# Adjacency and two-graph layers on one core: the first stage's Gram in two passes, its slots moved, folds of 64 columns

**Profiler page.** How to read it: one execution, slowest core, us unless ns; L and a number is a source line. 1 busy time by engine, 2 the same in 40 slices (tenths; PEclk the granted TensorE clock), 3 DMA queues, 4 the chain that set the end, 5 groups by cost and what they waited for, 6 DMA issues and landing times.

```text
span 1109.8 us, 19906 instructions
## 1 busy us (share of the span) xinstructions
PE 1014.9 (91%) x7368; PEld 588.4 (53%) x7388; DVE 797.9 (72%) x1733; ACT 559.3 (50%) x919; POOL 229.7 (21%) x239
## 2 busy tenths in 40 slices
PE   3898998667779999999999999999999999999994
PEld 1454555444535555655555555555555555565552
DVE  7878866999864567667676676767677676767756
ACT  7686775321145454555555454455545455554521
POOL 2554555000311211111121111111111111111100
PEclk9999999989789999999999999999999999999996
DMA  7333720000000002021120202112020210201002
GB/s 260 112 94 108 266 77 1 1 1 1 0 1 2 1 1 77 1 77 39 39 77 1 77 1 77 42 36 77 1 77 1 76 44 34 77 1 39 13 27 76
DMA packets 27908, 55.87 MB, mean 50 GB/s; under 512 B 1061, under 2 KB 1189, under 8 KB 27813
## 3 DMA queue, kind: packets, MB, share of 16 engines
q1 hardware_dynamic: 27812, 54.60, 14.4%
HBM read 37.81 MB, written 16.78 MB: 49 GB/s over the span
## 4 chain that ended last, share of the span: by engine, by line
PE 55%; issue 10%; POOL 2%; DVE 2%; ACT 2%; ACTq 0%; POOLq 0%
PE bank L1242 17%; PE bank L1243 17%; PE bank L1244 17%; PE bank L1492 2%; PE bank L1440 2%; POOL arena L403 1%; ACT arena L686 1%; POOL arena L427 1%; DVE xr L1207 0%; DVE arena L1089 0%; DVE arena L1110 0%; ACT arena L692 0%; ACT arena L545 0%; DVE arena L1185 0%; DVE arena L1161 0%
## 5 line engine op out<-in xcount | busy, mean ns | idle before, releaser
L1242 PE MATMUL bank<-arena 128*128 128x128 f16 (+2 forms) x832 | 195.1, 258 | 6.3 <-DVE arena L1089 3.5
L1243 PE MATMUL bank<-arena 128*128 128x128 f16 (+2 forms) x832 | 194.9, 258 | 0.0
L403 POOL TENSOR_TENSOR arena<-arena 128x512 f16<-128x512 f32 x64 | 79.4, 1241 | 554.4 <-ACT arena L545 491.0
L1244 PE MATMUL bank<-arena 128*128 128x128 f16 (+2 forms) x832 | 190.9, 258 | 0.0
L1089 DVE SCALAR_TENSOR_TENSOR arena<-bank,arena 128x512 f16<-128x512 f32 x128 | 87.9, 686 | 60.6 <-ACT arena L692 60.6
L692 ACT ACTIVATE arena<-bank 128x512 f16<-128x512 f32 x128 | 76.2, 596 | 103.1 <-PE bank L1244 103.0
L679 ACT ACTIVATE arena<-bank,bias_col,undo 128x512 f32<-128x512 f32 x64 | 49.7, 777 | 148.3 <-PE bank L1244 148.3
L1242 PEld LDWEIGHTS bank<-arena 128*128 128x128 f16 x832 | 81.7, 98 | 49.8 <-issue 10.7
L1243 PEld LDWEIGHTS bank<-arena 128*128 128x128 f16 x832 | 81.8, 98 | 35.7 <-issue 1.3
L1242 PE MATMUL bank<-wvo_hi,arena 128*128 128x512 f16 x256 | 97.5, 381 | 0.0
L1243 PE MATMUL bank<-wvo_lo,arena 128*128 128x512 f16 x256 | 97.5, 381 | 0.0
(11 more groups left out here) (259 smaller groups left out, 2244.4 us busy)
## 6 DMA issues: line engine op xcount, KB each, us to landing
xr<-in_x SPq DMA_DIRECT2D x31, 1024.0 KB, 5.4
out_x<-xr SPq DMA_DIRECT2D x15, 1024.0 KB, 4.3
xr<-in_x SPq DMA_DIRECT2D x2, 512.0 KB, 4.2
raw<-in_L_gnn_W_lang SPq DMA_DIRECT2D x1, 1024.0 KB, 7.8
raw<-in_L_gnn_W_grav SPq DMA_DIRECT2D x1, 1024.0 KB, 10.2
raw<-in_L_gnn_W_V SPq DMA_DIRECT2D x1, 1024.0 KB, 13.9
raw<-in_L_gnn_W_O SPq DMA_DIRECT2D x1, 1024.0 KB, 15.5
out_x<-xr SPq DMA_DIRECT2D x4, 256.0 KB, 2.1
```

What stands on the lines that cost most here:

```text
L403: gp.tensor_tensor(h_lo[j % 2], hf[j % 2], h_hi[j % 2], ALU.subtract).then_inc(hlo_ok, 1)
L1242: mm(out_, lh, rh, start=start, stop=False, **kw)
L1243: mm(out_, lh, rl_, start=False, stop=False, **kw)
L1244: return mm(out_, ll, rh, start=False, stop=stop, **kw)
```

**Old kernel.**

| what | before |
|---|---|
| median of three runs | 1113.17 us (1111.75 to 1114.04) |
| the profiled execution: its time, its span | 1111.95 us, 1109.8 us |
| PE busy over the span | 1014.9 us, 91% |
| DVE busy | 797.9 us, 72% |
| ACT busy | 559.3 us, 50% |
| POOL busy | 229.7 us, 21% |
| mean granted TensorE clock | 0.975 |

**Reference program.**

```python
# x: (64, 128, 512) fp32 = (B, L, N); adj (128, 128)
h = relu(layernorm(x))
# first layer: a graph over the N = 512 columns
xn = transpose(h, (2, 0, 1))                       # N, B, L
x_norm = xn / max(norm(xn, axis=-1), 1e-12)
mean_sim = einsum('nbl,mbl->nm', x_norm, x_norm) / B      # 512 x 512, symmetric
A = mean_sim kept at the k = 153 largest of each row, self left out, else 0
An = dinv[:, None] * A * dinv[None, :]             # dinv = rsqrt(A.sum(axis=0))
x = x + transpose(einsum('sd,sbl->dbl', An, xn @ adj) + bias)
# second layer, on relu(layernorm(x)) of each of the 64 tiles: two 128 x 128
# kernels (cosine and Gaussian), causal rows, mixed, times v, times W_O
```

**Patch.** The products of high and low parts are no longer made both ways. In each row block i the high x low product is made for all 512 columns, once: its part right of the diagonal goes into GRAM, and its part up to and with the diagonal into new PSUM areas (CROSS). After the last tile ScalarE copies the CROSS areas out, and fourteen fp32 products with the identity add their transposes to GRAM (on the diagonal the block and its transpose), before the rectification.

The Gram follows the broadcast by four slots instead of three, ScalarE rounds a tile one slot after VectorE normalised it, and there are five normalised tiles and six pairs of parts instead of four of each. ScalarE makes h two slots ahead instead of three, and its square one ahead instead of two. VectorE's statistics of the next step are spread anew over the slots, the chain's pieces stand ahead of a slot's statistics, and the variance and mean terms come at slots 6 and 7 instead of 4 and 6. GpSimd makes a low part ahead of the step's inverse deviations. The search's folds end in 64 columns instead of 128, with twice the matmuls, and the reduction reads 3 x 64 elements.

```diff
 LAG = 13
-GRAM_LAG = 3
+GRAM_LAG = 4
+XN_BUF = 5
+PART_BUF = 6
 RING = 16
...
 LOW_BITS = 16
+FOLD = 64
 LN_EPS = 1e-5
...
 hsq = [carve("one", N) for _ in range(4)]
-xn = [carve("one", N) for _ in range(4)]
-xn_hi = [carve("one", N // 2, F16) for _ in range(4)]
-xn_lo = [carve("one", N // 2, F16) for _ in range(4)]
+hsq_all = arena[:, RING * N:RING * N + 4 * N]
+xn = [carve("one", N) for _ in range(XN_BUF)]
+xn_hi = [carve("one", N // 2, F16) for _ in range(PART_BUF)]
+xn_lo = [carve("one", N // 2, F16) for _ in range(PART_BUF)]
 stats = carve("one", 6 * S1).rearrange("p (k s) -> p k s", s=6)
...
 GRAM = [bank[i][:, 0:N - P * i] for i in range(NC)]
+CROSS = [bank[1][:, N - P:N], bank[2][:, N - 2 * P:N], bank[3][:, N - 3 * P:N], bank[7][:, 0:N]]
+cross = [hsq_all[:, i * (i + 1) // 2 * P:(i + 1) * (i + 2) // 2 * P] for i in range(NC)]
 RB = [bank[4], bank[5]]
...
 rb_mm, xn_done, xhi_done, xlo_done = map(sem, ("rb_mm", "xn_done", "xhi_done", "xlo_done"))
-gram_done = sem("gram_done")
+gram_done, cross_ok, sim_full = sem("gram_done"), sem("cross_ok"), sem("sim_full")
 xn_free = sem("xn_free")
...
         pool.wait_ge(xn_free, q + 1)
-        gp.tensor_tensor(xn_lo[q % 4], xn[q % 4], xn_hi[q % 4], ALU.subtract).then_inc(xlo_done, 1)
+        gp.tensor_tensor(xn_lo[q % PART_BUF], xn[q % XN_BUF], xn_hi[q % PART_BUF], ALU.subtract).then_inc(xlo_done, 1)
...
             q = s * S1 + k - LAG
+            if 0 <= q < B:
+                low_part(q)
             if k == 5 and s + 1 < NS:
                 rstd_of(s + 1)
-            if 0 <= q < B:
-                low_part(q)
...
-    def back(q, j):
+    def back(q):
         act.wait_ge(xn_done, q + 1)
         act.wait_ge(xn_free, q + 1)
-        sc.copy(xn_hi[j % 4], xn[j % 4]).then_inc(xhi_done, 1)
-    def step1(s, ahead, slots):
+        sc.copy(xn_hi[q % PART_BUF], xn[q % XN_BUF]).then_inc(xhi_done, 1)
+    def step1(s):
         for k in range(S1):
-            if k in slots:
-                back(s * S1 + k - LAG, (k - LAG) % S1)
-            if k == 0 and slots:
+            n = s * S1 + k
+            if 0 <= n - LAG - 1 < B:
+                back(n - LAG - 1)
+            if k == 0 and 0 < s <= NS:
                 inverse_norm(s - 1)
-            if ahead and k < S1 - 3:
-                make_h_1(s, k + 3)
-            if ahead and k < S1 - 2:
-                square(s, k + 2)
-            if ahead > 1 and k == S1 - 2:
+            if k < S1 - 2 and s < NS:
+                make_h_1(s, k + 2)
+            if k < S1 - 1 and s < NS:
+                square(s, k + 1)
+            if k == S1 - 1 and s + 1 < NS:
                 make_h_1(s + 1, 0)
...
                 square(s + 1, 0)
-            if ahead > 1 and k == S1 - 1:
-                make_h_1(s + 1, 2)
-                square(s + 1, 1)
+            if s == NS and 0 < k <= 4:
+                if k == 1:
+                    act.wait_ge(w_in, 64)
+                sc.activation((t_hi + t_lo)[k - 1][:].rearrange("p c m -> p (c m)"),
+                              raw[k - 1][:].rearrange("p c m -> p (c m)"),
+                              ACT.Square, accum_out=w_sq[:, k - 1:k]).then_inc(wsq_ok, 1)
...
     square(0, 0)
-    make_h_1(0, 2)
-    square(0, 1)
-    step1(0, 2, ())
+    step1(0)
...
     sc.activation(gates[:, 1:2], SB[:, 1:2], ACT.Exp, scale=-2.0).then_inc(gate_e, 1)
-    step1(1, 2, range(LAG - S1, S1))
-    for s in range(2, NS - 1):
-        step1(s, 2, range(S1))
-    step1(NS - 1, 1, range(S1))
-    for k in range(S1):
-        back(NS * S1 + k - LAG, (k - LAG) % S1)
-        if k == 0:
-            inverse_norm(NS - 1)
-        if 0 < k <= 4:
-            if k == 1:
-                act.wait_ge(w_in, 64)
-            sc.activation((t_hi + t_lo)[k - 1][:].rearrange("p c m -> p (c m)"), raw[k - 1][:].rearrange("p c m -> p (c m)"),
-                          ACT.Square, accum_out=w_sq[:, k - 1:k]).then_inc(wsq_ok, 1)
-    for k in range(LAG - S1):
-        back((NS + 1) * S1 + k - LAG, (k - LAG) % S1)
+    for s in range(1, NS + 2):
+        step1(s)
...
     for i in range(NC):
-        act.wait_ge(gram_done, i + 1)
+        act.wait_ge(gram_done, min(i + 2, NC))
+        sc.copy(cross[i], CROSS[i]).then_inc(cross_ok, 1)
+    for i in range(NC):
+        act.wait_ge(sim_full, i + 1)
         sc.activation(sim[:, i, i * P:N], GRAM[i], ACT.Relu,
...
         dve.wait_ge(rb_mm, q + 1)
-        if q >= 4:
-            dve.wait_ge(xlo_done, q - 3)
-            dve.wait_ge(xhi_done, q - 3)
-        ve.scalar_tensor_tensor(out=xn[j % 4], in0=h_tile(q), scalar=XN_SCALE * SS_SCALE ** 0.5,
+        if q >= XN_BUF:
+            dve.wait_ge(xlo_done, q - XN_BUF + 1)
+            dve.wait_ge(xhi_done, q - XN_BUF + 1)
+        ve.scalar_tensor_tensor(out=xn[q % XN_BUF], in0=h_tile(q), scalar=XN_SCALE * SS_SCALE ** 0.5,
                                 in1=RB[j % 2][:], op0=ALU.mult, op1=ALU.mult).then_inc(xn_done, 1)
...
-    at_slot = ((0,), (1,), (2, 3), (4, 5), (6, 7), (), (), ())
+    at_slot = ((0, 1), (), (2,), (), (3, 4), (5, 6), (7,), ())
...
             if k in slots:
-                normalise(q, (k - LAG) % S1)
+                normalise(q, q)
             if k == 1 and slots:
                 refine(s - 1)
-            if ahead and k == S1 - 2:
-                x_nmr(s + 1)
+            if k == 2 and slots:
+                high_part_r(s - 1)
+            if k == 3 and slots:
+                lower_parts_r(s - 1)
             if ahead:
...
                     x_stats(s + 1, t)
-            if k == 2 and slots:
-                high_part_r(s - 1)
-            if ahead:
                 for t in at_slot[k]:
                     x_aggr(s + 1, t)
-            if k == 3 and slots:
-                lower_parts_r(s - 1)
-            if ahead and k == S1 - 4:
+            if ahead and k == S1 - 2:
                 x_var(s + 1)
+            if ahead and k == S1 - 1:
+                x_nmr(s + 1)
...
         q = (NS + 1) * S1 + k - LAG
-        normalise(q, (k - LAG) % S1)
+        normalise(q, q)
     dve.wait_ge(s_nmr, NS)
...
             dve.wait_ge(folded, rounds + i + 1)
-            ve.tensor_reduce(count[:, 0:c], SB[:, 0:c * P].rearrange("p (c m) -> p c m", c=c), X,
+            ve.tensor_reduce(count[:, 0:c], SB[:, 0:c * FOLD].rearrange("p (c m) -> p c m", c=c), X,
                              ALU.add).then_inc(search, 1)
...
-    pe.sem_inc(xn_free, 4)
+    pe.sem_inc(xn_free, PART_BUF)
     pe.wait_ge(c_step, 7)
...
         pe.wait_ge(xlo_done, q + 1)
-        hi, lo = xn_hi[j % 4], xn_lo[j % 4]
+        if start:
+            pe.wait_ge(gate_e, 2)
+        hi, lo = xn_hi[q % PART_BUF], xn_lo[q % PART_BUF]
         for i in range(NC):
-            if i and stop:
+            own, diag_end = hi[:, i * P:(i + 1) * P], (i + 1) * P
+            last = mm(GRAM[i], own, hi[:, i * P:N], start=start and i == 0, stop=stop, skip_group_check=True)
+            if i < NC - 1:
+                last = mm(GRAM[i][:, P:], own, lo[:, diag_end:N], start=False, stop=stop, skip_group_check=True)
+            last = mm(CROSS[i], own, lo[:, 0:diag_end], start=start, stop=stop, skip_group_check=True)
+            if stop:
                 last.then_inc(gram_done, 1)
-            last = split_product(GRAM[i], (hi[:, i * P:(i + 1) * P], lo[:, i * P:(i + 1) * P]),
-                                 (hi[:, i * P:N], lo[:, i * P:N]), start, stop)
-        last.then_inc(gram_done if stop else xn_free, 1)
+        if not stop:
+            last.then_inc(xn_free, 1)
...
+    pe.wait_ge(cross_ok, NC)
+    for i in range(NC):
+        for c in range(i, NC):
+            at = slice((c - i) * P, (c - i + 1) * P)
+            last = mm(GRAM[i][:, at], cross[c][:, i * P:(i + 1) * P], ident[:], start=False, stop=c > i,
+                      skip_group_check=True)
+            if c == i:
+                last = mm(GRAM[i][:, at], ident[:], cross[c][:, i * P:(i + 1) * P], start=False, stop=True,
+                          skip_group_check=True)
+        last.then_inc(sim_full, 1)
     pe.wait_ge(upper, NC)
...
             pe.wait_ge(masked, (NC - 1) * i + c + 1)
-            for p in range(NC):
-                last = mm(SB[:, c * P:(c + 1) * P], ident_b[:], compared[:, c, p * P:(p + 1) * P], start=(p == 0),
-                          stop=(p == NC - 1))
+            for at in range(0, N, FOLD):
+                last = mm(SB[:, c * FOLD:(c + 1) * FOLD], ident_b[:], compared[:, c, at:at + FOLD],
+                          start=(at == 0), stop=(at == N - FOLD))
         last.then_inc(folded, 1)
```

**After the run.** Run time went up by 1.6%.

The change makes the kernel slower: 1130.29 us median (1129.16 to 1130.68, four runs) against 1112.82 us (four runs) of the kernel before, a ratio of 1.0155 with a 95% interval of 1.0137 to 1.0173. All times here are medians of fast runs: one of the four runs with TensorE kept busy took 1236.19 us at a mean granted clock of 0.841 and is left out of its median.

What follows compares the result with a forecast made beforehand. The prediction took TensorE to bound the first stage, VectorE after the change. Full steps 10, plus last tiles 4, minus the end's addition 4, plus folds 5 gave 15 us off 1113.2: 1098 us, between 1090 and 1107.

Steps and rivals of the forecast that it cites:

- TensorE bounds the first stage: First stage: TensorE, busy 17.9 of every 20 us, bounds it, closely followed by VectorE at 16.9, plus one stall a step.
- a step of 18.4 us: First stage after the change: VectorE becomes the bound, its 16.9 busy us and its waits making a step 18.4 us.
- the 10 us forecast for six steps: First stage: six full steps at 18.4 us instead of 20 were to give 10 us.
- TensorE's one wait a step: First stage: about 2 us a step waiting for the inverse-norm chain's last piece, which should go.
- VectorE's wait at the mean terms: First stage, L751: with variances finished one slot ahead instead of two, 0.7 us a step becomes perhaps 1.2.
- the strongest way to a slower kernel: Step's seam: ScalarE's stall for late terms replaces the removed one; with folds gaining nothing, 1117 us; slower given 0.04.
- The last 24 tiles: End of the first stage, without statistics: TensorE's, giving 24 x 0.21 = 5 us, of which 4 were counted.
- The addition of the lower blocks at the end: After the last tile: four copies and fourteen fp32 products, 2.5 us, with last copy and handovers costing 4 us.
- The folds of 64 columns: Search: reduction from 552 ns to about 350, 30 rounds giving 6 us, of which 5 were counted.

**Why the prediction was wrong.**

The kernel was forecast to go from 1113 to 1098 us and went to 1130 us. The main cause of the loss is the new place of the layernorm terms. VectorE finishes the variances at slot 6 and the mean terms at slot 7 of each step of eight tiles, where it finished them at 4 and 6, so ScalarE can't begin the next step's h in time: it waits 3.6 us a step instead of 0.8. With VectorE's statistics, these terms and GpSimd's inverse deviations put back to their slots, and nothing else, the changed kernel took 1109.5 us, 20.8 us less, and its step fell from 23.9 to 20.2 us.

**The step that failed: that TensorE bounds the first stage.** The prediction read it from 17.9 busy us of 20, took 1.7 us a step off TensorE's work, and then let VectorE's 16.9 busy us and its waits set a step of 18.4 us. Busy time set the step neither before nor after. In the trace of before, two engines hand each other the whole step, and TensorE is in neither hand:

```profile
74.08 1.11 DVE L751 SCALAR_TENSOR_TENSOR nmr_all<-arena,rstd_all 128x8 f32<-128x8 f32 x1 [0.67 <-POOL rstd_all L378]
...
75.33 1.52 ACT L469 ACTIVATE arena<-xr,nmr_all,rstd_all 128x512 f32<-128x512 f32 x2 [0.83 <-DVE nmr_all L751]
...
79.86 0.31 ACT L486 ACTIVATE arena<-arena 128x128 f32<-128x128 f32 x1
...
80.20 0.80 DVE L763 TENSOR_TENSOR arena<-arena 128x128 f32<-128x128 f32 x1 [0.22 <-ACT arena L486]
...
94.29 1.11 DVE L751 SCALAR_TENSOR_TENSOR nmr_all<-arena,rstd_all 128x8 f32<-128x8 f32 x1 [0.67 <-POOL rstd_all L378]
```

The mean terms (L751) release ScalarE at 75.33; it works without a pause until the exponential of the inverse norms ends at 80.17; that releases the refinement (L763) at 80.20, and VectorE then works without a pause, but for the 0.67 us wait for GpSimd's power, until it has the next mean terms at 95.40. ScalarE starts again at 95.54, 20.21 us after 75.33. VectorE reaches the refinement only 0.22 us before ScalarE is ready, so the handover is a close one. With the Gram in two passes as the only change TensorE was busy 16.7 us in a step instead of 18.2, VectorE waited 0.88 us for the exponential instead of 0.22, and the step stayed at 20.2 us (20.4 in the mean of five); the kernel took 1115.0 us against 1112.5. So the 10 us forecast for six steps weren't there to be had from TensorE's columns.

**The price of the late terms was put on the wrong engine.** The prediction had TensorE's one wait a step, for the last piece of the inverse-norm chain, go away, and VectorE's wait at the mean terms grow from 0.7 to 1.2 us. Both happened, the second to just 1.22 us. But the lateness is paid by ScalarE and handed on. TensorE then waits 2.7 and 1.9 us for the first two squares of the step, VectorE 3.8 us for a broadcast that TensorE's order puts behind them. As the strongest way to a slower kernel the prediction did name this stall, ScalarE wanting the terms just as VectorE gets them. It let it merely replace the old one, at no net cost, and came to 1117 us with folds that gain nothing (leaving out the gain of 4 us that it had counted for the last tiles). The stall cost 3.7 us a step.

**The stall has two prices, and the second wasn't foreseen.** For some 6 us from its second wait on TensorE runs at the lower of its two levels, 1.2 GHz (a granted clock of 0.50 there, 0.86 in the mean of the step): the Gram there takes 2.7 us instead of the 1.4 of later slots, and the broadcast comes late by the difference. When TensorE was given small matmuls to do in its waits, the clock stayed at 1.00 and the step fell from 23.9 to 21.6 us, the kernel from 1130.3 to 1119.6. The same 21.6 us showed in a step at clock 1.00 when the Gram alone was put back to three products (1122.9 us). So of the 3.7 us by which a step grew, 1.4 are the chain through the late terms and 2.3 the lower clock that its waits bring. With the late terms alone in the kernel before, the two are 1.0 us in a step at clock 1.00 and 2.7 us together in one at 0.93. The Trainium skill's page "TensorE: Matmul & The Clock Gate", section "What's actually happening", has the array's clock set by how busy it has been; the traces agree, with 0.86 a step with the waits and 1.00 with them filled.

**ScalarE's shorter lead may take part; its share isn't shown.** The prediction gave it no price. It isn't needed for a loss: with the late terms alone in the kernel before, ScalarE's lead untouched, the kernel took 1124.1 us against 1112.4. With h three slots ahead and squares two again in the changed kernel, and the terms still late, one run took 1117.5 us and a step about 21.6 us instead of 23.9. But in that run the mean terms also took 0.17 us instead of 1.11, as no subtraction of GpSimd ran beside them, and no run separates the two. With the terms early the short lead made nothing slower (20.2 us a step).

**The tail was mis-sized.** The last 24 tiles, whose slots have no statistics, were to give 4 us. From the start of their first step to the last Gram they took 49.5 us before, 46.4 with the two-pass Gram as the only change, and 50.6 in the changed kernel, as that first step still begins with the stall. So the Gram gave 3.1 us there, and the stall took it back and 1.1 more.

**What was right.** The addition of the lower blocks at the end was put at 4 us and took 4.3: the last Gram is followed by the mirror copy after 5.7 us instead of 1.4. The folds of 64 columns were put at 5 us and gave about 4.5 in the search: the reduction fell from 552 ns to 351, and TensorE's doubled matmuls stayed out of the way but for 1.1 us. No run has the folds alone, but the search, from the mirror copy to the threshold, takes 87.5 to 88.8 us in the traces of all five kernels with folds of 64 and 92.5 to 94.9 us in the three with 128. With the terms in their old slots the full steps but the first are as long as before, such small items are all that is left, and the kernel is 3.0 us faster (ratio 0.997).

With the early terms in the changed kernel a step is still 20.20 us, and its trace shows another loop, now with TensorE in it:

```profile
76.23 1.52 ACT L475 ACTIVATE arena<-xr,nmr_all,rstd_all 128x512 f32<-128x512 f32 x2 [0.82 <-DVE nmr_all L748]
...
80.61 0.42 PE L1254 MATMUL bank<-arena,onehot 128*32 128x128 f32 x8 [1.44 <-ACT arena L484]
...
82.40 0.38 PE L1267 MATMUL bank<-arena,pick 128*128 128x512 bf16 x1
...
82.81 0.69 DVE L787 SCALAR_TENSOR_TENSOR arena<-arena,bank 128x512 f32<-128x512 f32 x1 [0.80 <-ACT arena L497]
```

ScalarE's second square of the step, made one slot ahead, releases TensorE at 80.61; a Gram stands between that and the broadcast, which ends at 82.78, and VectorE, after 0.8 us of waiting, works from 82.81 without a pause, but for the wait for GpSimd, to the next mean terms. The profile puts the 0.8 us down to a rounding of ScalarE that ends at 82.81 too. By this reading the shorter lead is what now holds the step at its old length; left open is whether the longer lead would shorten it there, as no run has it in the new order with the terms early.

**What to carry to other kernels.**

An engine that is 90% busy needn't be the bound: follow one period of the pipeline from a releaser back to itself, and count only what lies on that loop. A value that many later instructions of another engine need, however small the instruction that makes it, should be placed by when that engine wants it, not by when its own engine has room. In a TensorE-heavy stage price a new wait twice, once as idle time and once as the half-speed stretch that may follow. Cutting TensorE's work can deepen the second: in the new order the full steps took 21.6 to 23.5 us with the three-product Gram and 23.9 with the lighter one.

**What the runs showed of the hardware.**

- Two waits of 2.7 and 1.9 us with only 0.4 us of matmuls between them were followed by some 6 us of TensorE at its lower level, 1.2 GHz (a granted clock of 0.50 from 88.00 to 94.00 us, a 512-column matmul of 0.61 us against 0.39), in the full steps of the changed kernel. The granted clock of the first full step reads 1.00 though its matmuls are as long as in the others (0.65 us for the sums of squares, 0.43 otherwise): the durations tell more than the record there.
- Small VectorE instructions stretched while GpSimd's subtraction ran: the same 128x128 cast took 0.86 us at 84.34 in the kernel before, beside a subtraction from 83.96 to 85.13, and 0.22 us at 92.78 in the changed one, ahead of a subtraction at 93.59. The mean terms, eight numbers a row, take 1.11 us beside such a subtraction, and they stand on the loop; with ScalarE's lead put back no subtraction ran beside them, and they took 0.17 us.
